# Units of 512 tokens with the leftover tokens of every image gathered in one unit, in place of 448 tokens a unit

## What was changed

`U` goes from 7 to 6 and `UT` from 448 to 512, so a tile has 128 tokens. 6 x 512 = 3072 tokens of an image are in the units; the 64 left over (`REM`) of each image are loaded, measured and normalised with the last unit of their pair. Their Hadamard stage has its own small matmuls (`h_left`), residual adds and statistics. They are then written to the output tensor in DRAM (`save_left`), read back for all pairs into a free part of X (`load_left`), and run through layers 1 to 3 as one unit of 8 x 64 = 512 tokens at place 44 (`DPOS`) of 49 (`NL`). That unit takes its layer-1 bias for each pair, so `gshift2`, `gscale2` and `ones` are kept for each pair. The Hadamard of the group-norm shift (`h_shift`) goes from 4 fp32 to 8 fp16 matmuls. The order of the calls in the `step` of each engine is another one.

```diff
-U = 7
+U = 6
 N = U * PAIRS
-UT = HW // U
+UT = 512
+REM = HW - U * UT
 K = 4
 TT = UT // K
+NL = N + 1
+DPOS = 44
+LEFT_SPLIT = {DPOS - 3: (0, 1, 2), DPOS - 2: (3, 4, 5), DPOS - 1: (6, 7)}
...
+            def save_left(q):
+                sp.wait_ge(s_res_left, q + 1)
+                put(q, U * UT, HW, s_saved)
...
+            def h_left(a):
+                if not 0 <= a < N or a % U < U - 1:
+                    return
+                free("a", "b")
+                parts = [xs_at(v, a, UT + REM)[:, :, UT:UT + REM] for v in (xs_hi, xs_lo)]
+                for i in range(2):
+                    for r, part in enumerate(parts):
+                        nc.tensor.matmul(hl[:, i, 0:REM], h16[:, AA, :], part[:, i, :], start=(r == 0), stop=False, ...
+                for r, part in enumerate(parts):
+                    nc.tensor.matmul(hl[:, 0, REM:2 * REM], h16[:, CCB, :], part[:, 2, :], ...
...
+                    if n == 0 and g == DPOS:
+                        for k in range(2):
+                            at = 2 * (2 * h + k) * TT + REM
+                            nc.tensor.matmul(dst[:, i, k * TW:(k + 1) * TW], ones[rows, at:at + TT], bias_rows[0][rows, k, :], ...
...
             def step(g):                       # TensorE
                 group(g, 0, 0)
                 transposes(g - 2, 1, 1)
                 h_ab(h_unit(g, 0))
                 group(g, 0, 1)
                 h_c(h_unit(g, 0))
+                h_left(h_unit(g, 0))
                 gn_means(gn2_pair(g), 1)
+                gn_means(gn1_pair(g), 0)
                 group(g - 1, 1, 0)
-                gn_means(gn1_pair(g), 0)
                 transposes(g, 0, 0)
                 l3_ab(g - 2)
+                group(g - 1, 1, 1)
                 transposes(g, 0, 1)
-                group(g - 1, 1, 1)
...
+            def residual_left(a):              # VectorE
+                dve.wait_ge(s_h_left, a // U + 1)
+                for b, h in enumerate((hl[:, 0, 0:REM], hl[:, 1, 0:REM], hl[:, 0, REM:2 * REM])):
+                    last = nc.vector.scalar_tensor_tensor(out=xleft(a, b), in0=h, scalar=h_bias[...], in1=xleft(a, b), ...
```

More of the change, by code:

```diff
@@ L36, with unit_at, place @@
 H_AHEAD = U + 1
[L37 to L40, removed]
+STATS_AHEAD = 2 * U + 2
+FIRST_H = {1: (6, -1), 2: (7, 8), 3: (9, -1), 4: (10, 11)}
+FIRST_XS = {0: (-1, 6), 1: (7, 8), 2: (-1, 9), 3: (10, 11)}
+FIRST_STATS = {0: (36, 36), 1: (36, 46), 2: (46, 46), 3: (46, 54)}
+NL = N + 1
+DPOS = 44
+LEFT_SPLIT = {DPOS - 3: (0, 1, 2), DPOS - 2: (3, 4, 5), DPOS - 1: (6, 7)}
+def unit_at(g):
+    if not 0 <= g < NL or g == DPOS:
+        return -1
+    return g - (g > DPOS)
+def place(a):
+    return a + (a >= DPOS)
 def h_unit(g, k):
-    if g < 6:
+    if g < 5:
         return FIRST_H.get(g, (-1, -1))[k]
@@ L130, in build @@
         rs = [sb(f"rs{n}", [TT, K, 2], F32) for n in (1, 2)]
-        bn = [sb(f"bn{n}", [128, 2, 3, U, BND], F32) for n in (1, 2)]
+        bn = [sb(f"bn{n}", [128, 2, 3, U + 1, BND], F32) for n in (1, 2)]
         gst = [sb(f"gst{n}", [128, 2, 4], F32) for n in (1, 2)]
@@ L138, in build @@
         gscale1 = sb("gscale1", [128, 2, 4], F32)
-        gscale2 = sb("gscale2", [128, 4], F32)
-        gshift = [sb(f"gshift{n}", [128, 4, n], F32) for n in (1, 2)]
+        gscale2 = sb("gscale2", [128, PAIRS, 4], F32)
+        gshift1 = sb("gshift1", [128, 4], F32)
+        gshift1_16 = sb("gshift1_16", [128, 2, 4], F16)
+        gshift2 = sb("gshift2", [128, 4, 2 * PAIRS], F32)
         h_bias = sb("h_bias", [128, 2, 3], F32)
@@ L169, in build @@
         s_res = sem("residual_done")
+        s_h_left = sem("h_out_leftover_ready")
+        s_res_left = sem("residual_leftover_done")
+        s_saved = sem("leftovers_saved")
+        s_left = sem("leftovers_loaded")
+        s_left_hi, s_left_lo = sem("leftovers_hi_ready"), sem("leftovers_lo_ready")
         s_bn = [sem("bn_stats_x"), sem("bn_stats_x1")]
@@ L189, in build, with wide, xcols, xleft @@
         s_store = sem("stored")
-        def xcols(g, b):
-            p, u = divmod(g, U)
+        def wide(a):
+            return UT + REM * (a % U == U - 1)
+        def xcols(a, b, tokens=UT):
+            p, u = divmod(a, U)
             at = (p % NX) * SLOT + b * BLK + u * UT
-            return X[:, at:at + UT]
+            return X[:, at:at + tokens]
+        def xleft(a, b):
+            at = (a // U % NX) * SLOT + b * BLK + U * UT
+            return X[:, at:at + REM]
+        def xs_at(t, a, tokens=UT):
+            at = (a % 2) * UT
+            return t[:, :, at:at + tokens]
         def scale1(q, b):
             return gscale1[:, q % 2, b:b + 1]
+        def scale2(q, b):
+            return gscale2[:, q, b:b + 1]
         stage = X[:, 2 * SLOT:3 * SLOT]
@@ L206, in build @@
         bscr = stage[:, 2304 + 2 * C:2304 + 4 * C].rearrange("p (n o) -> p n o", n=2)
-        xs32 = stage[:, 4096:4096 + 6 * UT].rearrange("p (a b t) -> p a b t", a=2, b=3)
+        xs32 = stage[:, 4096:4096 + 6 * (UT + REM)].rearrange("p (a b t) -> p a b t", a=2, b=3)
+        h32 = stage[:, 7552:7552 + 640].rearrange("p (b m) -> p b m", b=5)
+        left = stage[:, 0:3 * UT].rearrange("p (b t) -> p b t", b=3)
         escr = stage[:, 2304 + 4 * C:2306 + 4 * C]
@@ new lines, in put @@
+            def put(p, t0, t1, done):
+                at = (p % NX) * SLOT
+                sp.dma_start(out[2 * p:2 * p + 2, 0:CA, t0:t1].rearrange("i c t -> c i t"),
+                             X[:, at:at + 2 * BLK].rearrange("c (i t) -> c i t", i=2)[:, :, t0:t1]).then_inc(done, 16)
+                for i in range(2):
+                    sp.dma_start(out[2 * p + i, CA:C, t0:t1],
+                                 X[i * CC:(i + 1) * CC, at + 2 * BLK + t0:at + 2 * BLK + t1]).then_inc(done, 16)
@@ new lines, in store, with load_left @@
+                p, u = divmod(unit_at(g), U)
+                put(p, u * UT, (u + 1) * UT, s_store)
+            def save_left(q):
+                sp.wait_ge(s_res_left, q + 1)
+                put(q, U * UT, HW, s_saved)
+            def load_left(first, end):
+                sp.wait_ge(s_saved, 48 * end)
+                for i in range(2):
+                    lower = slice(i * CC, (i + 1) * CC)
+                    cols = slice(first * REM, end * REM)
+                    images = slice(2 * first + i, 2 * end, 2)
+                    sp.dma_start(left[:, i, cols].rearrange("c (p t) -> c p t", p=end - first),
+                                 out[images, 0:CA, U * UT:HW].rearrange("p c t -> c p t")).then_inc(s_left, 16)
+                    sp.dma_start(left[lower, 2, cols].rearrange("c (p t) -> c p t", p=end - first),
+                                 out[images, CA:C, U * UT:HW].rearrange("p c t -> c p t")).then_inc(s_left, 16)
@@ L235, in _ @@
             sp.dma_start(par[:, :], params).then_inc(s_small, 16)
             sp.dma_start(bst.rearrange("p n o -> p (n o)"), biases).then_inc(s_small, 16)
-            for g in range(U):
-                load(g)
-            sp.dma_start(cst[:, :], consts).then_inc(s_cload, 16)
+            for a in range(U):
+                load(a)
+            sp.dma_start(cst[:, :], consts[:, 0:640]).then_inc(s_cload, 16)
+            sp.dma_start(stage[:, 7552:7552 + 640], consts[:, 640:1280]).then_inc(s_cload, 16)
@@ L240, in _ @@
             sp.dma_start(stage[:, 0:2048], weights).then_inc(s_wload, 16)
-            for g in range(U, 2 * U):
-                sp.wait_ge(s_load[g - U], 48)
-                load(g)
+            for a in range(U, 2 * U):
+                sp.wait_ge(s_load[a - U], 48)
+                load(a)
+            save_left(0)
             sp.wait_ge(s_wlo, 3)
[L245 to L248, removed]
-                store(g)
-                if g + NX * U < N:
+            for a in range(2 * U, 3 * U):
+                sp.wait_ge(s_load[a - 2 * U], 96)
+                load(a)
@@ L251, in _ @@
+            for g in range(NL):
+                if g % U == U - 3 and g // U + 1 < PAIRS:
+                    save_left(g // U + 1)
+                store(g)
+                a = unit_at(g)
+                if 0 <= a < N - NX * U:
+                    sp.wait_ge(s_store, 48 * (a + 1))
+                    sp.wait_ge(s_load[a % U], 48 * (a // U + NX))
+                    load(a + NX * U)
+                if g == DPOS - 7:
                     sp.wait_ge(s_store, 48 * (g + 1))
-                    sp.wait_ge(s_load[g % U], 48 * (g // U + NX))
@@ L253, in _ @@
-                    load(g + NX * U)
-            sp.wait_ge(s_store, 48 * N)
+                    load_left(0, PAIRS - 1)
+                if g == DPOS - 5:
+                    load_left(PAIRS - 1, PAIRS)
+            sp.wait_ge(s_store, 48 * N + 64)
         @block.tensor
@@ L274, in gn_means @@
                 free("b")
-                for at, terms in ((0, (AA, CA_)), (4, (AC_, CCD))):
+                for at, terms in ((0, (0, 1)), (4, (2, 3))):
                     for r, m in enumerate(terms):
@@ L288, in h_shift @@
```

(125 more changed lines are left out.)

220 lines of the change are left out of this document (120 added, 100 removed).

## What the kernel has to compute

```python
def _gn(v, G=32, eps=1e-05):          # over an image's tokens and 6 channels
    g = v.reshape(B_, G, C_ // G, H_, W_)
    return ((g - mean(g)) / sqrt(var(g) + eps)).reshape(v.shape)

x = x + hadamard(_gn(x))              # 192x192 part of a scaled 256x256 Hadamard matrix, over channels
h = channels_last(_gn(x))
h = gelu(layernorm(h @ W1.T + b1, g1, beta1))    # 192 -> 192, each token
h = gelu(layernorm(h @ W2.T + b2, g2, beta2))
x = x + channels_first(h @ W3.T + b3)
```

## Baseline

| | before |
|---|---|
| median of 3 timed runs | 997.18 us |
| the profiled execution: its time, its span | 999.41 us, 997.6 us |
| busy over the span: PE, VectorE, ScalarE, GpSimd | 913.8, 844.8, 863.5, 614.1 us |
| busy in 300 to 500 us: the same four | 199.83, 188.17, 189.85, 134.42 us |
| busy in 800 to 960 us: the same four | 153.29, 101.00, 149.09, 108.81 us |
| busy in 0 to 75 us: the same four | 28.46, 57.12, 29.09, 23.02 us |
| granted PE clock in 100 to 960 us | 1.00 |

### One profiled run, no edit

One profiled execution on the slowest core, in us unless ns is written; L12 is line 12 of the kernel. 1 busy time (PEld: TensorE's weight loads), 2 busy tenths in 40 slices (PEclk: granted clock), 3 DMA queues, 4 the chain that ended last, 5 costly groups with the idle time before them and its releaser, 6 DMA issues.

```text
span 997.6 us, 24821 instructions
## 1 busy us (share of the span) xinstructions
PE 913.8 (92%) x9384; PEld 643.3 (64%) x9384; DVE 844.8 (85%) x1462; ACT 863.5 (87%) x2709; POOL 614.1 (62%) x477
## 2 busy tenths in 40 slices
PE   0647888999999999999999999999999999999985
PEld 0226655767776777777677777677777776677762
DVE  6698999999999999999999999999989887754442
ACT  0745987899999999899999999899999999899981
POOL 0443546666676767576666667567666766666762
PEclk9976999999999999999999999999999999999997
DMA  9751022132323223232322323132010111111111
GB/s 272 194 147 48 1 81 88 57 104 65 112 79 91 84 84 101 68 112 79 91 84 84 103 66 112 57 113 84 30 57 29 57 49 37 57 36 50 57 57 55
DMA packets 49079, 80.65 MB, mean 81 GB/s; under 512 B 5568, under 2 KB 48704, under 8 KB 48832
## 3 DMA queue, kind: packets, MB, share of 16 engines
q1 hardware_dynamic: 48960, 79.06, 25.9%
HBM read 40.51 MB, written 38.54 MB: 79 GB/s over the span
## 4 chain that ended last, share of the span: by engine, by line
PE 74%; DVE 10%; ACT 6%; POOL 5%; issue 1%; SPq 1%; DMA 1%; POOLq 0%; ACTq 0%
PE tm L425 21%; PE tm L420 9%; PE tp L437 8%; PE hl L357 6%; PE tm L414 5%; PE hl L320 4%; PE tp L444 3%; PE hl L362 3%; PE hl L380 3%; PE hl L375 3%; POOL ge_lo L638 2%; PE hl L325 2%; PE hl L342 2%; ACT z L515 2%; DVE bn L730 2%; DVE z L874 2%
## 5 line engine op out<-in xcount | busy, mean ns | idle before, releaser
L630 POOL TENSOR_TENSOR rs<-ssq,neg_half 112x4 f32<-112x4 f32 x224 | 248.4, 1109 | 240.5 <-ACT z L515 239.6
L638 POOL TENSOR_TENSOR ge_lo<-ge,ge_hi 128x448 f16<-128x448 f32 x224 | 326.2, 1465 | 68.2 <-ACT ge_hi L545 68.0
L515 ACT ACTIVATE z<-tm 112x194 f32<-112x194 f32 x896 | 284.8, 337 | 52.2 <-PE tm L425 52.1
L874 DVE TENSOR_TENSOR z<-tm,rs 112x768 f32<-112x768 f32 x224 | 212.9, 951 | 63.6 <-POOL rs L630 63.4
L515 ACT ACTIVATION_READ_ACCUMULATOR z<-tm 112x1 f32 x896 | 191.6, 214 | 0.0
L527 ACT ACTIVATE ge<-tp,par 128x448 f32<-128x448 f32 x224 | 163.3, 729 | 17.1 <-PE tp L437 16.4
L545 ACT ACTIVATE ge_hi<-ge 128x448 f16<-128x448 f32 x224 | 174.4, 779 | 3.6
L437 PE MATMUL tp<-cst,z 112*128 112x112 f32 x896 | 130.3, 268 | 7.6 <-ACT ge L527 4.1
L437 PEld LDWEIGHTS tp<-cst,z 112*128 112x128 f32 x896 | 91.3, 142 | 49.2 <-issue 37.2
L506 ACT ACTIVATE x_hi<-X,gscale 128x448 f16<-128x448 f32 x168 | 106.4, 674 | 14.7 <-DVE gscale L831 14.7
L425 PE MATMUL tm<-w_hi,x_hi 128*112 128x192 f16 x448 | 116.2, 259 | 0.0
(11 more groups left out here) (134 smaller groups left out, 2144.9 us busy)
## 6 DMA issues: line engine op xcount, KB each, us to landing
X<-x SPq DMA_DIRECT2D x56, 448.0 KB, 3.6
out<-X SPq DMA_DIRECT2D x56, 448.0 KB, 2.7
X<-x SPq DMA_DIRECT2D x112, 112.0 KB, 3.7
out<-X SPq DMA_DIRECT2D x112, 112.0 KB, 2.8
X<-weights SPq DMA_DIRECT2D x1, 1024.0 KB, 11.5
cst<-consts SPq DMA_DIRECT2D x1, 704.0 KB, 9.6
X<-biases SPq DMA_DIRECT2D x1, 192.0 KB, 2.7
par<-params SPq DMA_DIRECT2D x1, 6.5 KB, 1.7
```

The lines of the kernel that those rows point to most:

```text
L515: last = nc.scalar.activation(z[n][:, 2 * h + k, i * TW:(i + 1) * TW], tm[h][:, i, k * TW:(k + 1) * TW], ACT.Square, scale=float(C) ** -0. ...
L630: nc.gpsimd.tensor_tensor(rs[n][:, 2 * h:2 * h + 2, :], ssq[n][:, 2 * h:2 * h + 2, :], neg_half[0:TT, 0:4].rearrange("p (i k) -> p i k", i=2),
L638: nc.gpsimd.tensor_tensor(ge_lo[n][:, g % 2, PART[h], :], ge[n][:, PART[h], :], ge_hi[n][:, g % 2, PART[h], :], ALU.subtract).then_inc(s_g ...
L874: nc.vector.tensor_tensor(z[n][:, 2 * h:2 * h + 2, 0:2 * C].rearrange("p k (i o) -> p i k o", i=2), tm[h][:, :, 0:2 * TW].rearrange("p i ( ...
```

## Expected

The prediction took TensorE as the bound in the steady stretch. Removing 52 to 54 us of its work gave about 944 us, and 6 us of waits made 950 us, 8 times in 10 between 934 and 970.

## On the chip

The edit saved 4.4% of the run time.

The kernel with units of 512 tokens takes 953.71 us (median of 4 runs, 951.97 to 955.79) against 997.67 us (997.07 to 999.67) for the kernel before on the same chip: a ratio of 0.9557, interval 0.9533 to 0.9581. That is 44 us less, 3.7 us above the 950 us of the prediction and inside its range. The spans of the two profiled executions are 951.6 and 997.6 us, 46.0 us apart.

What follows compares the result with a forecast made beforehand.

Steps and rivals of the forecast that it cites:

- The bound: Steady stretch: TensorE is the bound, busy 199.83 of 200 us, with VectorE at 94% and ScalarE at 95%.
- The removed work: TensorE: 54 us less for groups of layers 1 and 2, 5 to 8 for transposes, leftovers add 8; net 52 to 54.
- 1.93 us: TensorE time of one group of layer 1 or 2, 0.30 + 0.50 + 1.13; four of them 7.7 us a unit.
- the estimate of 1 us: Hadamard stage and layer 3: leftovers add some sixteen small matmuls in each of eight pairs, about 8 us in all.
- All of it on the path: Groups of layers 1 and 2: the 54 us of TensorE removed with seven units all shorten the path.
- Some waits will reach TensorE; I put 6 us on that: VectorE at 97%, with a fixed order and the group-norm chains, makes TensorE wait, giving back 6 us.
- 16.6 us: VectorE's work a unit after the change, up from 15.0, with leftover adds and statistics included.
- the give-back: The part of the gain lost again to VectorE through waits that reach TensorE, put at 6 us.
- The period forecast for TensorE: TensorE takes about 17.0 us a unit in the new units, against 16.6 for VectorE.
- The other side: VectorE and ScalarE stall TensorE over 1.4 us in some 36 steady units, ending about 1005 us; chance of slower 0.03.
- 944: Whole-kernel time in us after the 52 to 54 us less of TensorE, before VectorE gives part back.

## Looking back

### Why the prediction was right, and which of its steps were not

**The main cause of the measured outcome.** Six large units a pair instead of seven remove instructions whose time does not depend on how many tokens a tile has, on three engines at once. A steady pair, one of the six behind the first, went from 111.34 to 102.38 us (the last of the six from 108.72 to 99.69). TensorE's time is what counted first. With four extra matmuls a group in the new kernel (0.43 us each time) a steady pair took 110.64 us and the kernel 1010.95 us, above the kernel before at 999.28. But TensorE's time alone does not buy the result: with about 55 us of its work left out of the old units the kernel reached 979.17 us of 999.28, and a pair 108.63 us, with ScalarE 97.4% busy. With the new order of calls added to that cut a pair still took 108.35 us. What let the change go on to 102.38 is that the others shrank with it. The steady stretches, before and after (window, its length, PE, PEld, DVE, ACT, POOL busy, clock, DMA, GB/s):

```profile
200.00:756.00 556.00, 555.58 (x5861) 395.66 (x5858) 521.01 (x903) 526.96 (x1680) 374.13 (x290) 1.00 0.27 83
198.00:709.00 511.00, 499.39 (x5118) 334.52 (x5114) 485.69 (x855) 484.13 (x1438) 345.17 (x251) 1.00 0.30 91
```

From busy share times length of a pair, ScalarE (ACT) went from 526.96 / 556 x 111.34 = 105.5 to 484.13 / 511 x 102.38 = 97.0 us a pair (24 sets of squares instead of 28) and VectorE (DVE) in the same way from 104.3 to 97.3 us. Of those 7.0 us, 3.8 are four row norms, each 950 and 948 ns.

**The bound.** The prediction said that TensorE was the bound in the steady stretch. Right: with VectorE relieved by half of its statistics the old kernel's pair went only from 111.34 to 111.01 us. The first pair is another stretch, and the prediction did not set it apart: the same relief took it from 130.65 to 124.53 us.

**The removed work: 54 us for seven units' groups and 5 to 8 us of transposes, less 8 us for the leftovers, net 52 to 54 us.** The terms add up to 51 to 54, not 52 to 54. The mechanism is right, the term too small. TensorE's busy time fell by 74.5 us. With VectorE relieved, a pair took 100.6 us in the new units, so TensorE needs no more than that; in the old, relieved in the same way, a pair took 111.0. Block by block, from start to start and as the mean of four steady pairs, the kernel before at 111.34 us beside the relieved new one at 100.59:

- The groups of layers 1 and 2 fell by 8.8 us, from 51.1 to 42.3. The prediction took one as 1.93 us, the longest kind; the mean was 1.82. It counted on no change of that mean, and it is 1.76 now. The matmuls still start 82 to 83 ns apart, but the two gaps in a group where a weight load shows went from 127 to 93 ns and, in most groups, from 205 to 172, and the load itself from 130 ns for 112 tokens to 98 for 128. On the 196 groups that are left this is some 10 to 12 us that the prediction had at nothing.
- The transposes fell by 1.1 us, from 18.6 to 17.5: there are 24 blocks of them instead of 28, but one grew from 0.66 to 0.73 us, since transposes of 128 tokens start 109 ns apart and those of 112 tokens 95 to 96. At these lengths 224 blocks became 196 and 5.6 us less, within the 5 to 8 estimated.
- Layer 3 fell by 1.4 us and the Hadamard of the tokens rose by 0.4.
- The Hadamard of the shift takes 0.20 instead of 0.84 us (fp16 instead of fp32), which the prediction left out.
- The leftovers' small matmuls cost 0.63 us a pair, near the estimate of 1 us.
- The new order of calls is contained in these terms. Alone, in the old units, it gave 109.73 us instead of 111.34 (ratio 0.9928 for the whole kernel). The prediction gave the order no price.

**"All of it on the path."** This is the step that failed. The prediction took the gain as the same for every unit. The steady pairs gave 9.0 us each, 54.1 us for the six after the first. The first pair gave 0.4 us (130.65 to 130.26). There VectorE also has the Hadamard stage of the whole next pair to keep up with, two units of it in every other step. Neither less TensorE work in the old units (129.21) nor more in the new ones (130.22) moved this stretch by much; half the statistics left out in the new units did (120.59). The stretch behind the last start of a pair cost 10.3 us more: as many steps as before, with units a seventh larger and the leftover unit in place of the one saved. There each step is a loop through GpSimd, VectorE, TensorE and ScalarE, 15.16 us long instead of 14.17, and in the new kernel TensorE is busy for 88.7 and ScalarE for 94.2 of 100 us.

**"Some waits will reach TensorE; I put 6 us on that."** Right in kind, too small in size. TensorE's idle time rose from 83.8 to 112.3 us, by 28.5: 13.5 in the six steady pairs, 6.5 in the first pair, 7.3 in the last stretch and 1.2 ahead of them. Leaving out half of VectorE's statistics gave back 102.38 - 100.59 = 1.8 us in a steady pair, 9.0 us in the six (611.32 to 602.31). The relieved kernel took 934.5 us instead of about 954, so that half of the statistics is worth about 20 us, first pair included. VectorE's own work was not larger than forecast: 97.3 / 6 = 16.2 us a unit against 16.6. (Its sum has a slip too: 15.0 us and 16 blocks of 67 ns are 16.1, not 16.3.) So what failed is not the forecast of its work but that of what its waits cost.

So the removal was some 20 us too small and the give-back about as much too small. The two errors nearly cancelled. That 950 us came within 3.7 us of 953.71 is luck in this measure. The period forecast for TensorE, 17.0 us a unit, lies between what the relieved kernel took, 100.59 / 6 = 16.8, and the 102.38 / 6 = 17.06 with VectorE's waits in it.

**The other side.** The forecast risk was that VectorE and ScalarE stall TensorE by over 1.4 us a unit and end at about 1005 us. What relieving VectorE gave back was 1.8 / 6 = 0.3 us a unit. And 1.4 us in 36 units are 50 us, which added to 944 make 994, not 1005.

What stays open: what the leftover unit with its way through DRAM costs beyond a common unit was not measured apart. The three steps in which it passes layers 1, 2 and 3 are 15.16 us long each, like the steps behind them. Nor was ScalarE relieved alone, so its share beside VectorE's in the new kernel is read from the chain of waits (31% against 39%) and not shown.

### What to carry to other kernels

Ask of each instruction whether its time grows with the tile: what doesn't grow is saved by larger tiles on every engine at once, and here that mattered, since a cut of the bounding engine alone gave 2.7 of its 7.0 us a pair before the next engines stopped it. Sum a saving by stretch, not by unit: a start that another engine sets gives none, and an end where each step is one loop through all engines pays for the larger unit. After a change check the chain of waits again, as a matmul busy time of 98% no longer meant that TensorE was the bound.

### What the runs showed of the hardware that was not expected

- A weight load of 128 fp16 columns takes 98 ns, one of 112 columns 130 ns. The fp32 loads of the transposes, of 128 columns in both kernels, take 141 ns. The Trainium skill (TensorE: Matmul & The Clock Gate, section "Weight-path perf modes — Fast Weight Load (FWL) and DoubleRow") says that the fast load is on when there are 128 weights and the type is not fp32; the trace agrees on both points. Behind it the gap between two matmuls of 192 columns stayed at 82 to 83 ns, so most of it is hidden: a group gained 0.06 us.
- The same four fp32 transposes take 0.53 us behind layer 3's matmuls and 0.38 us behind a group of layer 1 or 2 (in the chain of waits, from end to end), with TensorE idle in neither case.
- Four matmuls of 192 columns put ahead of a group cost 0.43 to 0.44 us. They start 82 to 93 ns apart, like others in a running sequence; the rest is a gap of 178 ns between the last of them, on all 128 rows, and the bias matmul on 64 rows behind it.
- The first pair of the new kernel had a mean granted clock of TensorE of 0.85 (67 to 197 us), 0.91 before (69 to 199 us), so that part of it ran at 1.2 and part at 2.4 GHz, with TensorE busy for 104.6 and 110.8 of 130 us. Why the grant fell by more than before was not tested. It does not set the length of this stretch by itself: with the four extra matmuls a group it was 0.90, and the first pair 130.22 us.
